# A block kernel on one core: the experts of both streams as a third stream with borrowed PSUM banks

**Trace summary.** The page is one execution under the profiler, slowest core; times in us unless marked ns, Lnnn a source line. Parts: engine busy times, 40 slices in busy tenths (PEclk is TensorE's granted clock), DMA queues, the critical chain, the costliest instruction groups (busy, mean ns, idle before and its releaser), DMA issues.

```text
span 1412.1 us, 29992 instructions
## 1 busy us (share of the span) xinstructions
PE 1221.4 (86%) x11446; PEld 850.2 (60%) x11446; DVE 905.8 (64%) x2920; ACT 868.7 (62%) x2237; POOL 362.2 (26%) x580
## 2 busy tenths in 40 slices
PE   7879988878988988888999799788899799898787
PEld 5546555646864655565776566556677465565466
DVE  3966676553685776765376666776546767767643
ACT  3426677538652766755775477774576467776563
POOL 0710343100281132311154022231015402422103
PEclk9889999989998998999999999999999999999999
DMA  8121000000013000000011200000001210000000
GB/s 299 49 80 23 2 1 1 1 5 5 5 59 81 15 2 1 1 1 5 5 50 29 77 4 1 1 2 1 5 9 50 74 30 2 1 1 1 1 1 8
DMA packets 31791, 34.84 MB, mean 25 GB/s; under 512 B 19168, under 2 KB 23712, under 8 KB 31136
## 3 DMA queue, kind: packets, MB, share of 16 engines
q1 hardware_dynamic: 31648, 32.92, 7.8%
HBM read 25.46 MB, written 7.44 MB: 23 GB/s over the span
## 4 chain that ended last, share of the span: by engine, by line
PE 53%; ACT 19%; DVE 16%; issue 4%; DMA 3%; POOL 2%; SPq 1%; DVEq 0%; POOLq 0%; ACTq 0%
ACT arena L1415 5%; PE ps L795 4%; ACT arena L1164 4%; PE ps L557 4%; PE ps L780 3%; PE ps L772 3%; PE ps L728 3%; ACT arena L1468 2%; DVE small L1958 2%; PE ps L1069 2%; DMA idxb<-idx_scratch 2%; PE ps L657 2%; PE ps L530 2%; PE ps L1052 2%; PE ps L1088 2%
## 5 line engine op out<-in xcount | busy, mean ns | idle before, releaser
L1164 ACT ACTIVATE arena<-ps 128x512 f32<-128x512 f32 (+7 forms) x560 | 258.7, 485 | 235.0 <-PE ps L580 31.3
L2106 POOL TENSOR_TENSOR arena<-arena 128x512 f32<-128x512 f32 x64 | 80.9, 1275 | 310.0 <-DVE arena L1609 308.7
L1415 ACT ACTIVATE arena<-arena,small 128x128 f32<-128x128 f32 (+1 forms) x256 | 129.9, 511 | 2.2 <-DVE small L1895 1.9
L1584 DVE CUSTOM_DVE_ANT_0 arena<-ps,mask_w_bf 128x128 f32<-128x128 f32 (+1 forms) x256 | 67.6, 321 | 65.9 <-PE ps L671 65.6
L530 PE MATMUL ps<-mean_mat 128*128 128x256 bf16 x612 | 88.0, 287 | 15.3 <-ACT arena L1164 11.7
L1958 DVE TENSOR_REDUCE small<-ps 128x4 f32<-128x1024 f32 x64 | 75.5, 1219 | 29.3 <-PE ps L1052 29.0
L1362 ACT ACTIVATE arena<-arena,small 128x224 f32<-128x224 f32 (+1 forms) x128 | 56.6, 448 | 49.7 <-DVE small L1843 49.7
L1468 ACT ACTIVATE arena<-ps 128x512 f32<-128x512 f32 x128 | 66.6, 602 | 31.3 <-PE ps L1088 31.1
L530 PEld LDWEIGHTS ps<-mean_mat 128*128 128x128 bf16 x612 | 58.8, 102 | 41.5 <-issue 16.6
L2032 DVE TENSOR_TENSOR arena<-arena,ps 128x512 f32<-128x512 f32 x64 | 42.9, 686 | 60.9 <-ACT arena L1524 47.8
L1819 DVE TENSOR_TENSOR gath<-ps,rank_tab 96x512 f32<-96x512 f32 x96 | 62.4, 680 | 29.5 <-PE ps L565 15.3
(11 more groups left out here) (288 smaller groups left out, 2934.4 us busy)
## 6 DMA issues: line engine op xcount, KB each, us to landing
idxb<-idx_scratch SPq DMA_DIRECT2D x24, 512.0 KB, 5.2
score_scratch<-arena SPq DMA_DIRECT2D x96, 64.0 KB, 1.7
w_experts<-in_experts SPq DMA_DIRECT2D x3, 1088.0 KB, 17.1
w_wqkv<-in_wqkv SPq DMA_DIRECT2D x1, 1536.0 KB, 9.2
arena<-score_scratch SPq DMA_DIRECT2D x96, 16.0 KB, 2.1
arena<-in_x SPq DMA_DIRECT2D x8, 128.0 KB, 2.2
out_x<-arena SPq DMA_DIRECT2D x8, 128.0 KB, 1.8
packed<-in_packed SPq DMA_DIRECT2D x2, 503.0 KB, 4.0
```

What stands on the lines that cost most here:

```text
L1164: return act.activation(dst, src, ACT.Copy)
L1415: ins = act.activation(probs, probs, ACT.Exp, bias=nb[s][:, i, h:h + 1], scale=cqs[s][:, T, hh_:hh_ + 1], accum_out=ls[s][:, i, h:h + 1])
L1584: ins = dve.tensor_tensor_reduce(masked[:, h, 0:n], bank[h % 2][:, n * (h // 2):n * (h // 2) + n], mask, 1.0, least(h), ALU.add, ALU.max, ...
L2106: ins = pool.tensor_tensor(own, own, turned, ALU.add)
```

**Old kernel.**

- measured, median of 3 (lowest to highest): 1416.68 us (1406.8 to 1420.68)
- profiled execution: own time, span: 1413.97 us, 1412.1 us
- mean granted TensorE clock: 0.968 of full speed
- TensorE matmul busy: 1221.4 us, 86%
- VectorE busy: 905.8 us, 64%
- ScalarE busy: 868.7 us, 62%
- GpSimd busy: 362.2 us, 26%
- chain that ended last: TensorE 53%, ScalarE 19%, VectorE 16%, issue 4%, DMA 3%

**Computes.**

```python
# h = layernorm(x) * (1 + cb) + sb, and out = x + gb * moe(h)
gates = jnp.einsum('bsd,ed->bse', x, gate_w)
scores = jax.nn.sigmoid(gates.astype(jnp.float32))
_, inds = jax.lax.top_k(scores + expert_bias, K)            # K = 8 of E = 16
selected = jnp.take_along_axis(scores, inds, axis=-1)
selected = selected / selected.sum(axis=-1, keepdims=True) * ROUTE_SCALE
combine = jnp.einsum('bske,bsk->bse', jax.nn.one_hot(inds, E), selected)
hg = jnp.einsum('bsd,eid->bsei', x, w_gate)
hu = jnp.einsum('bsd,eid->bsei', x, w_up)
ye = jnp.einsum('bsei,edi->bsed', jax.nn.silu(hg) * hu, w_down)
y = jnp.einsum('bsed,bse->bsd', ye, combine)
y = y + (jax.nn.silu(x @ shared_gate_w.T) * (x @ shared_up_w.T)) @ shared_down_w.T
```

**Change tried.** The experts leave the two streams. On each engine a third generator works through the experts of all eight sequences in turn (b = 0 to 7), and the order tables, now pairs of stream and run length, merge three streams. Its SBUF buffers are one set, `late`, shared by all sequences, with waits on the sequence before. Its PSUM banks are lent: for each of 18 uses of a sequence the table LENT names one of all eight banks. The owner notes with `claim`, ahead of each use of a bank, which signal says that it is empty again; `borrow` waits on that signal, and the owner's next `claim` waits for the return. All merging tables (STEPS_IN_TURN, BUSY) have new contents; BUSY sums to 437 small matmuls where it summed to 612. In the shared sequence, gates of a group now come in two halves, each with its own bank, and the downs of a group go into the banks of its ups. The next round of a stream starts once route_mm has read x. Not shown: the new tables, further calls of claim, and the moved halves of VectorE and GpSimd.

```diff
...
 def turns(engine):
 
-    s = 0
-    for n in STEPS_IN_TURN[engine]:
-        yield from [s] * int(n, 36)
-        s = (s + 1) % NS
+    runs = STEPS_IN_TURN[engine]
+    for s, n in zip(runs[::2], runs[1::2]):
+        yield from [int(s)] * int(n, 36)
 
 
...
-    "expert_mm": ["route_mm", "e_gate", "e_up", "e_down"] + EXPERT_MM + (["e_down"] * 2 + EXPERT_MM) * 3 + ["e_down"] * 2,
-    "expert_act": ["route_exp", "x_res", "e_silu", "e_silu", "e_silu"] + ["e_tmp", "e_silu", "e_silu"] * 3 + ["e_tmp"],
+    "expert_mm": (["route_mm", "e_gate", "e_up"] + ["e_gate"] * 2 + ["e_down"] + ["e_up"] * 2
+                  + (["e_gate"] * 2 + ["e_down"] * 2 + ["e_up"] * 2) * 3 + ["e_down"] * 2),
+    "expert_act": ["route_exp", "x_res", "e_silu", "e_silu", "e_silu"] + ["e_silu", "e_silu", "e_tmp"] * 3 + ["e_tmp"],
...
+class Loans:
+
+    def __init__(self):
+        self.emptied, self.returned = {}, {}
+
+    def claim(self, pe, bank, *emptied):
+        if bank in self.returned:
+            pe.wait_ge(*self.returned.pop(bank))
+        self.emptied[bank] = emptied
+
+    def borrow(self, pe, bank, returned):
+        for wait in self.emptied.pop(bank, ()):
+            pe.wait_ge(*wait)
+        if bank in self.returned:
+            pe.wait_ge(*self.returned.pop(bank))
+        self.returned[bank] = returned
...
-        self.moe_g, self.moe_h = part(1536, 1024), part(2560, 1024)
-        self.y = three(8736, NT, D)
-        self.y2 = three(8992, NT, D)
-        self.x_res = three(9248, NT, D)
-        self.gate_row = part(9504, D)
-        self.tmp = four(9632, 2, NT, D)
-        self.routes = four(10144, 6, NT, E1)
...
+LATE = 4096
+LOANS = 18
+
+
+class LateViews:
+
+    def __init__(self, base):
+        def part(first, n):
+            return base[:, first:first + n]
+
+        self.hT = part(0, L)
+        self.moe_g, self.moe_h = part(256, 1024), part(1280, 1024)
+        self.y, self.y2 = (part(2304 + 256 * i, 256).rearrange("p (k n) -> p k n", k=NT) for i in range(2))
+        self.tmp = part(2816, 512).rearrange("p (j k n) -> p j k n", j=2, k=NT)
+        self.x_res = part(3328, 256).rearrange("p (k n) -> p k n", k=NT)
+        self.gate_row = part(3584, D)
+        self.routes = [part(3712 + 192 * s, 192).rearrange("p (i k e) -> p i k e", i=6, k=NT) for s in range(NS)]
...
+        def lent(b, n):
+            return int(LENT[LOANS * b + n])
+
+        def before_in_experts(s, r):
+
+            return (1 - s, r) if s else ((1 - s, r - 1) if r else None)
...
+        def expert_sync(sp):
+            for b in range(B):
+                s, of = b % NS, Signals(sig, b % NS)
+                of.r = b // NS
+                yield
+                sp.wait_ge(*of.at("y_ready", 1))
+                sp.dma_start(out[b, :, :].rearrange("(t p) d -> p t d", p=P), late.y).then_inc(sig(f"y_stored{s}"), 16)
...
+            def claim(used, *emptied):
+                for i in used:
+                    loans.claim(pe, 4 * s + i, *(at(name, n) for name, n in emptied))
...
+                claim([2], ("ln_rstd", n + 1))
                 keep_busy(bank[2][:, 0:L])
                 pe.wait_ge(*at("ln_squared", n + 1))
                 mm(bank[2][:, 0:L], mean_mat[:, :], m.sq, start=True, stop=True).then_inc(*one("ln_var"))
...
                 pe.wait_ge(*at("x_loaded", 16))
                 if (r, s) == (0, 1):
                     pe.wait_ge(sig("absorbed"), 1)
-                if r > 0:
-                    pe.wait_ge(*at("e_silu", 0))
+                claim([0], ("xT_copied", 1))
                 for k in range(NT):
                     last = pe.transpose(bank[0][:, cols(k)], m.x_tok[:, k, :], ident[:, :])
                 last.then_inc(*one("x_turned"))
                 yield
+                claim([1], ("ln_out", 1))
...
+        def expert_tensor(pe):
+            mm = pe.matmul
+            signals = [Signals(sig, s) for s in range(NS)]
+            for b in range(B):
+                s, of = b % NS, signals[b % NS]
+                of.r = b // NS
+                m, at, one = mem[s], of.at, of.one
+
+                def borrowed(n, name, count):
+                    loans.borrow(pe, lent(b, n), at(name, count))
+                    return ps[:, lent(b, n), :]
+
+                yield
+                bank = borrowed(0, "x_res", 1)
                 pe.wait_ge(*at("ln_out", 6))
                 for k in range(NT):
-                    mm(bank[3][:, E1 * k:E1 * k + E1], m.hT[:, cols(k)], gate_w[:, :], start=True, stop=True)
+                    mm(bank[:, E1 * k:E1 * k + E1], late.hT[:, cols(k)], gate_w[:, :], start=True, stop=True)
                 for k in range(NT):
-                    pe.transpose(bank[3][:, P + P * k:P + P * k + P], m.xT[:, cols(k)], ident[:, :])
-                mm(bank[3][:, 3 * P:], bc(modT[:, 11, b], 1, P), ident[:, :], start=True, stop=True).then_inc(*one("route_mm"))
-                expert_gates(0)
-                expert_ups(0)
-                yield
+                    pe.transpose(bank[:, P + P * k:P + P * k + P], m.xT[:, cols(k)], ident[:, :])
+                mm(bank[:, 3 * P:], bc(modT[:, 11, b], 1, P), ident[:, :], start=True, stop=True).then_inc(*one("route_mm"))
+                yield
+                bank = borrowed(1, "e_sum", 1)
+                mm(bank[:, 0:L], experts[:, 0, 0, :], late.hT, start=True, stop=True).then_inc(*one("e_gate"))
+                mm(bank[:, L:], experts[:, 1, 0, :], late.hT, start=True, stop=True).then_inc(*one("e_up"))
+                ups = [bank, None]
                 for i in range(1, 6):
-                    yield
-                    if i == 1:
-                        pe.wait_ge(*at("x_res", 1))
-                    yield from expert_downs(i - 1)
                     if i < 5:
-                        yield
-                        if i == 1:
-                            pe.wait_ge(*at("e_hidden", 1))
-                        else:
-                            pe.wait_ge(*at("e_silu", 2 * i - 1))
-                        expert_gates(i)
-                        yield
-                        pe.wait_ge(*at("e_sum", i))
-                        if i > 1:
-                            pe.wait_ge(*at("e_tmp", i - 1))
-                        expert_ups(i)
-                    yield
+                        for j in range(2):
+                            yield
+                            bank = borrowed(4 * i - 2 + j, "e_silu", 2 * i + j)
+                            for h in range(2):
+                                last = mm(bank[:, L * h:L * h + L], experts[:, 0, 4 * i - 3 + 2 * j + h, :], late.hT, start=True, stop=True)
+                            last.then_inc(*one("e_gate"))
+                    yield
+                    pe.wait_ge(*at("e_hidden", 2 * i - 1))
+                    for j in range(1 if i == 1 else 2):
+                        for h in range(1 if i == 1 else 2):
+                            e = 0 if i == 1 else 4 * i - 7 + 2 * j + h
+                            for k in range(NT):
+                                first = L * (2 * j + h) + P * k
+                                last = mm(ups[j][:, L * h + P * k:L * h + P * k + P], late.moe_h[:, first:first + P],
+                                          experts[:, 2, e, :], start=True, stop=True)
+                        last.then_inc(*one("e_down"))
+                    if i < 5:
+                        ups = []
+                        for j in range(2):
+                            yield
+                            name, count = ("e_sum", i + 1) if j == 0 else ("e_tmp", i)
+                            ups.append(borrowed(4 * i + j, name, count))
+                            for h in range(2):
+                                last = mm(ups[j][:, L * h:L * h + L], experts[:, 1, 4 * i - 3 + 2 * j + h, :], late.hT, start=True, stop=True)
+                            last.then_inc(*one("e_up"))
 
         @block.tensor
         def _(pe):
             pe.wait_ge(sig("packed_loaded"), 16 * PACKED_LOADS)
             pe.wait_ge(sig("centered"), 1)
-            streams = [tensor_stream(pe, s) for s in range(NS)]
+            streams = [tensor_stream(pe, s) for s in range(NS)] + [expert_tensor(pe)]
...
+        def expert_scalar(act):
+            signals = [Signals(sig, s) for s in range(NS)]
+            for b in range(B):
+                s, of = b % NS, signals[b % NS]
+                of.r = b // NS
+                at, one = of.at, of.one
+                last = before_in_experts(s, of.r)
+
                 yield
                 table(act, LN_AND_EXP)
                 act.wait_ge(*at("route_mm", 1))
+                bank = ps[:, lent(b, 0), :]
+                act.activation(rt[s][:, 0, :, :], bank[:, 0:NT * E1].rearrange("p (k e) -> p k e", k=NT), ACT.Exp, scale=-1.0)\
                    .then_inc(*one("route_exp"))
+                if last is not None:
+                    act.wait_ge(*Signals(sig, last[0]).at("y_ready", 1, last[1]))
```

(93 more changed lines are left out.)

227 lines of the change are left out of this document (105 added, 122 removed).

**Outcome.** The edit saved 2.4% of the run time.

The changed kernel takes 1381.72 us (median of 4 runs, 1373.73 to 1387.57) against 1416.6 us (median of 4) before: 34.9 us less, a ratio of 0.9756 with a 95% interval of 0.9722 to 0.979. The profiled execution took 1387.57 us, with a span of 1385.7 us at a mean granted clock of 0.958. It is the slowest of the four; the fastest, 1373.73 us, had a clock of 0.968, that of the profiled execution before.

The account below looks back on a forecast made before the run. TensorE was taken to bound the kernel, with about 279 us carrying no result. Some 60 us filled by experts less 12 us given back made 48 us off 1416.7: 1369 us, range 1325 to 1418.

Parts of the forecast that it names:

- That gaps would be filled by the experts: On TensorE, expert matmuls fill a fifth to a quarter, some 60 us, of 279 us of gaps and constant matmuls.
- Where they would be filled: Local attention, TensorE busy only 16.02 of 20 us, was read as uneven gaps where nothing else is ready.
- The early start of the next round: At the end of a round, a stream may begin its next round before its experts are done; no size given.
- That the tail gives back 8 us: At the kernel's end, the last sequence's experts are less well covered than before, a thinner tail costing 8 us.
- the give-back: Loss set against the 60 us filled: 12 us, from the thinner tail (8 us) and waits (4 us).
- waits on lent banks and buffers: In the experts' stream, waits on lent banks and on the single set of late buffers give back 4 us.
- The rival that ScalarE's table loads double: In attention, scattered Silu halves double ScalarE's 101 us of table loads, ending at about 1440 us; chance of slower 0.12.
- That fewer small matmuls are the gain: On TensorE, 175 fewer small matmuls, 0.144 us each, 25 us, counted as gap or filler replaced by work.

**Why the prediction was right in its main point, and where it was not.**

**The main cause.** The kernel became faster, 1381.7 us after 1416.6 us, because the experts now cost less beside the main streams. With the experts left out of both kernels, the kernel before took 0.9407 and the changed one 0.951 of the time before: the experts cost 84 us before and 35 us after, 49 us less (42 us by the medians), and the main streams by themselves are 10 to 15 us slower in the new order (1342.5 against 1332.0 us). One reservation: without experts both kernels ran at a granted clock of 0.90 instead of 0.96 to 0.97, so these costs are what each order pays for its experts with the clock's part in it, not matmul time alone.

**That gaps would be filled by the experts: right, a little smaller.** The forecast had 279 us of gaps and small matmuls before, and a fifth to a quarter of them, 60 us, filled. In the traces their sum fell from 278.7 to 231.2 us, by 47.5 us or 17%.

**Where they would be filled: wrong.** The forecast read the local attention, with TensorE busy 16.02 of 20 us, as the place with room. The order put no expert there: of the third stream's matmuls all 280 between 320 and 640 us are over by 480 us, and gaps between 520 and 640 us, in the local attention, stayed (19.7 us before, 18.8 us after). What filled was a stretch behind the start of the mixture, where the next rounds have their front, their choice of keys and their gather: from 60 to 160 us behind stream 0's routing matmul (the start of the mixture), the gaps of three rounds together fell from 35.2 to 17.5 us, 17.7 of the 22.4 us by which all gaps fell. The idle time ahead of the gather's matmuls went from 25.8 to 11.6 us. Not all of that is the experts' doing, as with them left out of both kernels it is 30.1 us in the old order and 21.4 us in the new one. The forecast put down two things as one, that work is free to move and that the tables move it far.

**The early start of the next round: right as seen in the traces.** Before, the first transpose of stream 0's second round came 38.6 us after the routing matmul, and after the change 2.9 us ahead of it. The long front of a round so runs beside the experts of its own stream, and the last routing matmul of the last sequence came 14.0 us earlier (1351.8 us instead of 1365.8). Without the experts the early start showed no gain: with them left out, the new order still started its next round 3 us ahead of the routing matmul, the old one 20 to 25 us behind it, and the new one took 10.6 us more.

**That the tail gives back 8 us: wrong, it gave a gain.** From the last routing matmul to the end it was 46.3 us before and is 33.9 us now. The forecast thought of one sequence's experts alone at the end, which TensorE covers less well, and indeed it was busy 25.2 of the last 34 us after and 36.9 of the last 46 us before. A row has the window in us, its length, then busy us and count of TensorE's matmuls, its weight loads, VectorE, ScalarE and GpSimd, the granted clock, and the DMA's share and GB/s:

```profile
1366.00:1412.00 46.00, 36.90 (x226) 33.27 (x224) 20.93 (x58) 18.02 (x47) 13.78 (x19) 0.96 0.02 7
```

```profile
1352.00:1386.00 34.00, 25.23 (x139) 22.08 (x137) 13.43 (x40) 11.59 (x29) 7.23 (x10) 0.85 0.03 8
```

But there is less left to do: stream 0's last routing matmul stood 15.4 us ahead of stream 1's before (1350.4 and 1365.8 us) and stands 39.6 us ahead of it now (1312.2 and 1351.8 us), so that before the experts of both last sequences ended together (226 matmuls were left), and now stream 0's are through before stream 1's begin (139 matmuls are left). The tail was 12.4 us of the 26.4 us that the span lost.

**What was mis-sized: the give-back.** 48 us of net gain were forecast, 60 us filled less 12 us given back by the tail (8 us) and by waits on lent banks and buffers (4 us), and 34.9 us were measured. In the two profiled executions, whose spans differ by 26.4 us, the filled 47.5 us were met by 21.1 us more of useful matmul time, for which the forecast had no term. Waits on lent banks were near their size: by what ended the idle time, 2.4 us ahead of expert matmuls go to ScalarE's work for a main stream, and 2.8 us ahead of matmuls of the local attention to ScalarE's work for the experts.

Most of the 21.1 us stands in the experts: the rows of their matmuls add up to 199.9 us before and 218.6 us after. The median gate matmul took 379 ns in both, but the longest took 382 ns before and 795 ns after, so some experts ran slower than any did before. From 1352 to 1358 us, at a granted clock of 0.59, eight gates took 3.34 us, where eight others took 1.89 us at full clock. The mean clock was 0.958 instead of 0.968. Taken as time at 1.2 GHz, half of full speed, that is (1 - 0.968) x 2 x 1412.1 = 90 us before and (1 - 0.958) x 2 x 1385.7 = 116 us after. This estimate gives 26 us more at half speed, which can account for up to 13 us of longer matmuls; the rest of the 21.1 us is open. In the timed runs of the changed kernel the time also goes with the clock: 1373.73 us at 0.968, 1379.76 at 0.966, 1383.68 at 0.96, 1387.57 at 0.958. The profiled one is the slowest of them.

Fewer gaps did not bring a higher clock here: the changed kernel has 168.3 us of gaps at 0.958 and the kernel before 190.7 us at 0.968. A larger difference did show: with the experts out, and gaps of 248 and 254 us, the granted clock was 0.90. The Trainium skill, TensorE: Matmul & The Clock Gate, Part 1 (What's actually happening), says that the throttled state is the default and that activity releases it. The runs without experts agree; the first pair shows that the sum of the gaps alone does not set the mean clock.

**The rival that ScalarE's table loads double: it did not come.** They went from 79 to 85, 7.8 us more. ScalarE's busy share went from 62 to 63%.

**That fewer small matmuls are the gain: no.** The change also dropped 175 of 612 constant matmuls. With none in either kernel the times were 1444.35 and 1390.41 us, a distance of 54 us, which is more than with them.

**What stays open.** Whether the early start or the loans between the streams carry the lower cost of the experts is not settled. The table of loans has 72 of 144 in banks of the other stream, so they are used; but neither part was undone under the changed kernel's own order. Tried in orders made afresh, with the next round held back (1622.4 us) or with own banks only (1625.6 us), neither cost anything against a base with both parts, but that base took 1648.0 us, so far from the changed kernel that it says nothing of it. The base has the changed kernel's matmuls without the small ones, which took 1390.4 us in their own order. Nor was it tested what the new shape of the expert block does by itself: gates in two halves with a bank each, and the downs in the banks of their ups. The idle time ahead of the downs fell from 12.5 to 7.2 us, and that may be a part of the lower cost.

**What to carry to other kernels.**

Work with few dependencies at the end of a stage can pay as a stream of its own that runs into the next stage's latency-bound front; look at which stretch it really reaches, as here it closed gaps around the gather and never got to the local attention. Count on less than the gaps show: in one pair of traces 47.5 us of gaps and small matmuls closed, and the span fell by 26.4 us. In engines that execute a fixed order, a structure can't be judged apart from its order: the same 10834 matmuls took 1390 us and 1648 us, so an A/B of structures needs orders of like quality, and measured ones.

**What the runs showed of the hardware that was not expected.**

What work costs beside other work can be far from its own length, as gaps and clock move with it. Taking out 200 us of expert matmuls from the kernel before saved 82 to 84 us only: the gaps rose from 190.7 to 247.9 us and the clock fell from 0.968 to 0.902. Taking out 612 small matmuls without any result, 88.0 us of busy time, made it 2.4% slower at a clock of 0.934. The order made afresh, with 139 us more gaps than the changed kernel's, lost another 112 us in longer matmuls, at a clock of 0.876 instead of 0.954.

In that order one can see both levels of the clock. Four matmuls of 128 x 256 took 1.03 us at 1253.39 us; behind a gap of 5.24 us, in which TensorE waited for ScalarE, four of the same took 2.04 us:

```profile
1253.39 1.03 PE L1240 MATMUL ps<-late,w_experts 128*128 128x256 f32 x4
1254.92 1.09 PE L922 MATMUL ps<-w_w_q,arena 64*128 64x512 f32 x2 [0.50 <-ACT arena L1268]
1261.25 2.04 PE L1240 MATMUL ps<-late,w_experts 128*128 128x256 f32 x4 [5.24 <-ACT late L1642]
```

The granted clock is 0.98 in the 20 us up to 1260 us and 0.50 in the 12 us from there:

```profile
1260.00:1272.00 12.00, 10.75 (x39) 6.66 (x40) 2.12 (x4) 5.05 (x13) 8.35 (x14) 0.50 0.02 3
1240.00:1260.00 20.00, 15.01 (x116) 9.91 (x115) 14.26 (x72) 14.19 (x27) 5.38 (x10) 0.98 0.09 19
```

The Trainium skill, TensorE: Matmul & The Clock Gate, Part 1 (What's actually happening), names two states, 1.2 and 2.4 GHz. The trace agrees: these two stretches are at half and at nearly full clock, and the four matmuls took twice as long at half clock.
